# Two marks of a path search: a difference moved from GpSimd to a comparison on VectorE

### Which function is being tuned?

```python
D = _pairwise_euclidean(small, large)          # 1500 x 56 distances for each of 8 sequences
# cost of every cell
r = d_ij + jnp.minimum(jnp.minimum(up, left), diag)
# walk back from the last cell to the first
choice = jnp.argmin(jnp.stack([cd, cu, cl]))   # diagonal, up, left
...
expanded = jnp.zeros((T_large, d)).at[j_idx].add(small[i_idx])
```

### What does the change do?

GpSimd makes only the first difference of a block. The second mark is made by a float32 comparison on VectorE, next to the comparison of the first difference with zero, which is now 500 columns wide and no longer 1,000. Both stand behind step 1 of the block after the one that they belong to (for the first block behind step 8); before, the comparison of 1,000 columns stood behind step 0 of the block after that. VectorE's wait before the ring of minima is written again is gone, since GpSimd no longer reads that ring.

```diff
@@ GpSimd
                 t, n = CODES[k]
-                nc.gpsimd.tensor_tensor(three(gaps[k % 2][:, 0:N_B]), R_slot(t, n, 1, C), R_slot(t, n, 0, C), ALU.subtract)
-                nc.gpsimd.tensor_tensor(three(gaps[k % 2][:, N_B:2 * N_B]), R_slot(t + 1, n, 0, C),
-                                        three(mring[:, t % (2 * TB) * C:(t % (2 * TB) + n) * C]), ALU.subtract
+                nc.gpsimd.tensor_tensor(three(gaps[k % 2][:, 0:N_B]), R_slot(t, n, 1, C), R_slot(t, n, 0, C), ALU.subtract
                                         ).then_inc(s_gap, 1)
@@ signs_of(k), VectorE
                 ve.wait_ge(s_gap, k + 1)
                 if k >= 2:
                     ve.wait_ge(s_code, k - 1)
-                nc.vector.tensor_scalar(moves[k % 2][:, :], gaps[k % 2][:, :], 0.0, None, ALU.is_lt).then_inc(s_nv, 1)
+                t, n = CODES[k]
+                nc.vector.tensor_tensor(three(never_of(k)), R_slot(t + 1, n, 0, C),
+                                        three(mring[:, t % (2 * TB) * C:(t % (2 * TB) + n) * C]), ALU.is_lt)
+                nc.vector.tensor_scalar(left_of(k), gaps[k % 2][:, 0:N_B], 0.0, None, ALU.is_lt).then_inc(s_nv, 1)
@@ the loop over the steps, VectorE
                 if t >= 1:
                     ve.wait_ge(s_scan, t)
-                if t % TB == 0 and t >= 2 * TB:
-                    ve.wait_ge(s_gap, min(t // TB - 1, SIDE))
                 nc.vector.tensor_tensor(m, R_slot(t, 1, 1, C), R_slot(t, 1, 0, C), ALU.min)
...
-                if t % TB == 0 and 2 * TB <= t < (SIDE + 2) * TB:
-                    signs_of(t // TB - 2)
+                if t == 2 * TB - 2:
+                    signs_of(0)
+                if t % TB == 1 and 2 * TB <= t < (SIDE + 1) * TB:
+                    signs_of(t // TB - 1)
```

More of the change, by code:

```diff
@@ L329, in build_gated_layers @@
         s_scan = sem("column_scanned")
-        s_gap = sem("moves_compared")
+        s_gap = sem("left_differences_ready")
         s_nvl = sem("last_not_left_marks_ready")
```

### What did one profiled run look like?

How to read it: one execution, slowest core, us unless ns; L and a number is a source line. 1 busy time by engine, 2 the same in 40 slices (tenths; PEclk the granted TensorE clock), 3 DMA queues, 4 the chain that set the end, 5 groups by cost and what they waited for, 6 DMA issues and landing times.

```text
span 513.1 us, 10171 instructions
## 1 busy us (share of the span) xinstructions
PE 422.1 (82%) x4013; PEld 252.1 (49%) x4013; DVE 369.7 (72%) x967; ACT 255.5 (50%) x442; POOL 91.3 (18%) x123
## 2 busy tenths in 40 slices
PE   8998777886888887100888899999999999989996
PEld 5444334444565673000334466666666666654443
DVE  7768999997666786866686888988889884462222
ACT  4565866765222681100103456666666667645443
POOL 1013333311000001777330000210210210200000
PEclk9999999989999999655789999999999999999999
DMA  7600574435423003992161005384483482000000
GB/s 279 248 0 24 176 211 133 141 125 146 131 60 114 9 1 71 221 234 83 50 150 36 1 3 113 71 181 92 93 182 83 102 273 59 1 1 1 0 1 18
DMA packets 28941, 50.28 MB, mean 98 GB/s; under 512 B 2470, under 2 KB 18622, under 8 KB 28894
## 3 DMA queue, kind: packets, MB, share of 16 engines
q1 hardware_dynamic: 27070, 45.96, 33.4%
q0 software_dynamic: 1536, 3.67, 2.9%
q10 hardware_dynamic: 288, 0.00, 0.0%
HBM read 39.96 MB, written 9.45 MB: 96 GB/s over the span
## 4 chain that ended last, share of the span: by engine, by line
PE 47%; DVE 31%; issue 10%; POOL 7%; ACT 2%; DMA 2%; DVEq 0%; POOLq 0%
PE banks L1635 7%; PE banks L1611 7%; POOL arena L569 7%; PE banks L1666 5%; PE banks L1708 5%; DVE work L1271 5%; DVE mx L1034 5%; PE banks L1723 4%; DVE arena L1245 4%; DVE arena L1295 2%; PE banks L1328 2%; DVE mx L1042 2%; PE banks L1479 2%; DVE work L1240 2%; PE banks L1332 2%
## 5 line engine op out<-in xcount | busy, mean ns | idle before, releaser
L1034 DVE TENSOR_REDUCE mx<-banks 112x1 f32<-112x500 f32 x168 | 107.1, 675 | 16.2 <-PE banks L1611 16.0
L777 ACT ACTIVATE arena<-banks 128x896 f32<-128x896 f32 x96 | 87.9, 917 | 48.1 <-PE banks L1666 47.5
L1350 PE MATMUL banks<-steps,one 128*128 128x500 f16 (+1 forms) x188 | 53.3, 377 | 33.9 <-DVE hcol L982 33.9
L1635 PE MATMUL banks<-arena 128*32 128x112 f32 (+1 forms) x1536 | 57.1, 265 | 1.5 <-ACT arena L777 0.8
L1611 PE MATMUL banks<-ctxT,arena 96*112 96x500 bf16 x144 | 54.7, 393 | 3.8 <-DVE mx L1034 1.1
L1635 PEld LDWEIGHTS banks<-arena 128*32 128x32 f32 (+1 forms) x1536 | 33.7, 109 | 21.5 <-issue 18.9
L1271 DVE SCALAR_TENSOR_TENSOR work<-twice,banks,arena 128x202 f32<-128x202 f32 x68 | 29.5, 434 | 18.6 <-PE banks L1479 18.6
L1350 PEld LDWEIGHTS banks<-steps,one 128*128 128x128 f16 x188 | 19.0, 103 | 48.0 <-issue 38.4
L1245 DVE TENSOR_TENSOR_SCAN arena<-work,arena 128x100 f32<-128x100 f32 x70 | 37.2, 531 | 7.3 <-ACT work L640 5.0
L1666 PEld LDWEIGHTS banks<-arena,ctxT 99*128 99x128 bf16 (+1 forms) x576 | 37.5, 103 | 9.9 <-issue 2.1
L1666 PE MATMUL banks<-arena,ctxT 99*128 99x112 bf16 (+1 forms) x576 | 41.2, 213 | 0.0
(11 more groups left out here) (272 smaller groups left out, 734.0 us busy)
## 6 DMA issues: line engine op xcount, KB each, us to landing
ctxT<-key_parts SPq DMA_DIRECT2D x36, 375.0 KB, 7.0
key_parts<-arena SPq DMA_DIRECT2D x32, 281.2 KB, 3.0
ctxT<-in_ctx_T SPq DMA_DIRECT2D x12, 500.0 KB, 8.8
arena<-key_parts SPq DMA_DIRECT2D x12, 375.0 KB, 7.8
ctxT<-in_ctx_nat SPq DMA_DIRECT2D x5, 750.0 KB
arena<-in_ctx_nat SPq DMA_DIRECT2D x3, 750.0 KB
arena<-in_L_ffn_W SPq DMA_DIRECT2D x1, 2048.0 KB, 9.7
arena<-in_fold_w SPq DMA_DIRECT2D x1, 768.0 KB, 5.9
```

The lines of the kernel that those rows point to most:

```text
L777: nc.scalar.activation(Pt[0:rows, g % 2, :].rearrange("p (a n) -> p a n", a=2), banks[0:rows, 2 + 2 * (g % 2):4 + 2 * (g % 2), 0:HQ // 2], ...
L1034: nc.vector.tensor_reduce(mx3[:, b % 2, u // NPIECE, u % NPIECE:u % NPIECE + 1], ps[k % 2][0:2 * NJ, 0:PIECE], AX_X, ALU.max).then_inc(s_m ...
L1350: nc.tensor.matmul(bank[:, 0:cols], one16[:, :], steps16[:, 0:cols], start=True, stop=True, skip_group_check=True)
L1635: last = nc.tensor.matmul(ps[6 + b % 2][q:q + 32, o:o + 2 * NJ], vals[0:rows, v0:v0 + 32], Pt[0:rows, g % 2, 2 * t * NJ:2 * (t + 1) * NJ], ...
```

### What were the times without the change?

| what | value |
| --- | --- |
| time of the profiled execution | 514.87 us |
| its span in the trace | 513.1 us |
| granted TensorE clock, mean | 0.949 |
| busy: PE, DVE, ACT, POOL | 422.1, 369.7, 255.5, 91.3 us |
| chain that ended last: PE, DVE, issue, POOL | 47%, 31%, 10%, 7% |
| chain from 40 to 150 us, by line: L1245, L1271, L1240, L1241, L1213 | 17.3%, 12.0%, 9.4%, 8.0%, 4.1% |
| idle time of DVE before L1245 from 45 to 145 us | 3.4 us, of which 1.4 behind ACT L640 |
| POOL L541 and L542, x12 each | 12.3 and 14.4 us busy |

### Faster or slower?

New time over old: 0.9963, so close to no change.

The kernel after takes 512.07 us (median of 10 runs, 511.49 to 513.61), the kernel before beside it 514.15 us (10 runs, 513.69 to 514.97). The ratio is 0.9963, 95% interval 0.995 to 0.9975: faster by 2.08 us. The profiled execution after took 511.63 us, its span is 509.9 us.

The account below looks back on a forecast made before the run. VectorE was taken to bound the kernel from about 40 to 120 us. Per block -0.69 - 0.32 + 0.58 + 0.19 = -0.24 us, ten blocks -2.4, first two +0.3, about 2.1 us gained: 512.5 us, range 511.2 to 514.2.

Parts of the forecast that it names:

- What held the kernel up: First column scan of a block: GpSimd's second difference costs the chain 0.69 us per block, and this goes away.
- What the new work costs: VectorE, per block: new comparison about 0.58 us on the chain, halved comparison with zero 0.19 in place of 0.32.
- The first two blocks: No scan of codes covers the first difference; VectorE gains 0.45 us of work each, partly hidden: +0.3 us in all.
- That all of it reaches the end: Behind the last scans: key copies, stores and path hops hang on them, so about 2.1 us should reach the end.
- The sum: Whole kernel: -2.4 us from ten blocks, +0.3 us from the first two, about 2.1 us at the end.
- The way to the other side: Remaining difference still holds up a scan, the 0.69 us stays, about 519.5 us; chance of slower 0.09.

### Why the prediction came true, step by step

**What held the kernel up: right, and this is the main cause of the result.** A column scan is the third of VectorE's three instructions in each of the 70 steps; five steps are a block. The prediction said that the second difference on GpSimd lengthens the first column scan of a block from 0.42 to 1.11 us and that taking it away gives back 0.69 us per block. Before the change ten scans took 1.10 to 1.15 us, each beside that difference, and one 0.77; after it all 70 take 424 to 429 ns. With the second difference put back alone, unread, the first scan took 1.10 to 1.15 us again, the block 6.48 us and not 5.78, and the kernel 519.68 us and not 512.07. With the place of the comparisons changed alone, and VectorE's wait for the ring of minima gone, the kernel took 514.54 us, which is the time before (ratio 0.9998, 0.9987 to 1.0009).

**What the scan waits for.** It ends a fixed time after GpSimd's instruction in every arrangement: 99.22 after 99.00 in the kernel before, 86.03 after 85.81 with the two differences swapped, 84.43 after 84.21 with the one difference started a step later. That is 0.22 us each time, and 0.21 to 0.23 for every scan that was held up in the six profiles, whatever the difference reads and whichever step it meets. So the scan waits for the instruction as a whole; it isn't slowed in proportion.

All differences read the ring of costs, which the column scan reads and writes, so by the experiments alone the cause could still be that both engines are at one tile. Later in the kernel before GpSimd works on a tile that VectorE doesn't touch (L580), while VectorE first subtracts a PSUM input from an SBUF one (L919) and then squares an SBUF tile (L920):

```profile
259.41 1.08 POOL L580 TENSOR_SCALAR_AFFINE_SELECT work<-work 24x1024 bf16<-24x1024 bf16 x1
259.79 0.27 DVE L919 TENSOR_TENSOR xc<-xT,banks 128x112 f32<-128x112 f32 x1 [0.74 <-PE banks L1310]
260.09 0.53 DVE L920 TENSOR_TENSOR xsq<-xc 128x112 f32<-128x112 f32 x1
```

The square takes 0.27 us elsewhere and here 0.53; it ends 0.13 us after GpSimd's instruction. In the six profiles it took 0.34 to 0.77 us at this place, as GpSimd's instruction had started earlier or later, and ended 0.13 or 0.14 us behind it each time. So no shared tile is needed. The subtraction, with one input from PSUM, started 0.38 us into the same GpSimd instruction and took its usual 0.27. And a GpSimd instruction that only writes, a memset, held up nothing: a hop of the path (L1271, which reads two SBUF tiles and one value per lane from PSUM) began and ended inside it and took 0.43 us, as all 68 of its kind did.

```profile
123.49 1.45 POOL L549 MEMSET arena<- 128x768 f32 x1 [18.46 <-DMA key_parts<-arena]
124.11 0.43 DVE L1271 SCALAR_TENSOR_TENSOR work<-twice,banks,arena 128x202 f32<-128x202 f32 x1 [0.27 <-PE banks L1479]
```

The Trainium skill, "SBUF — State Buffer", section "SBUF: two separate sides", states the rule that fits: GpSimd and a VectorE instruction with two SBUF inputs (against a GpSimd instruction that reads SBUF) lock a shared pair of ports for a whole instruction, and the one that comes second fully blocks. The pairs of ends agree with it, the square too. The size differs a little: a scan that did nothing while it was blocked would end 0.43 us after GpSimd and not 0.22. The column scan reads minima and distances, both in SBUF; the scan of codes reads one input from SBUF and one from PSUM, and it took 1.18 us with GpSimd beside it and 1.18 without. By that rule it should not be held up, and the trace agrees.

**What the new work costs: right, by two errors that cancel.** Forecast were 0.58 us for the new comparison and 0.19 for the halved comparison with zero, from start to start, in place of 0.32; the timeline after has 0.57 (96.74 to 97.31) and 0.20 (97.31 to 97.51). The chain pays 0.12 or 0.13 us less in both kernels: the next minimum starts 0.46 us behind the start of a column scan, a comparison already 0.35 behind it. From scan to scan the two cost 0.65 us after (97.87 - 96.39 = 1.48, less the 0.83 of a bare step), and the wide one cost 0.19 before (1.02, less 0.83, behind step 65). The difference is 0.46 us either way. The block got 0.24 us shorter, as forecast, and ten blocks 2.40 us.

**The first two blocks: a loss as forecast, but too large a one.** Forecast was a loss of 0.3 us, as no scan of codes covers GpSimd's difference there. From the scan of step 4 to that of step 14 the kernel after lost 0.13 us, since VectorE's wait for ScalarE ahead of the scan of step 10 hides most of the first pair of comparisons (it fell from 1.35 to 0.70 us). And it got 0.18 back behind step 65, where the last comparison with zero had stood, which wasn't counted in. Together this is a gain of 0.05; the term was missized by 0.35 us.

**That all of it reaches the end: right, but for a change of clock in one profile.** The prediction took for granted that the codes of the last blocks follow at the old pace. Between the last column scan and the first hop of the path the profile of the kernel after has 116.84 - 112.46 = 4.38 us, the one before 119.81 - 115.68 = 4.13. The rows by window show the granted clock in that stretch, before and after (window in us, its length, then busy us and count of PE, PEld, DVE, ACT, POOL, the granted clock, DMA share, GB/s):

```profile
115.70:119.80 4.10, 2.02 (x15) 1.54 (x15) 4.10 (x8) 0.52 (x1) 0.00 (x0) 1.00 0.06 18
```

```profile
112.50:116.80 4.30, 2.67 (x13) 2.27 (x14) 4.19 (x8) 0.04 (x1) 0.00 (x0) 0.67 0.01 2
```

The granted clock was 1.00 before and has a mean of 0.67 after. TensorE stood idle 2.84 us ahead of the first product of codes there (1.92 before), and that product of 404 columns took 0.50 us, 0.33 before. VectorE waits for these codes, which is where 0.25 us went. It is no fixed cost of the change: in the profiles of the four experiments the stretch is 4.14 us and the product takes 0.33, also in the two in which TensorE had stood idle as long, 2.79 us (comparisons moved alone) and 2.84 (difference started a step later).

**The sum.** A gain of 2.1 us was forecast, and the medians are 2.08 us apart. That they agree to 0.02 us is in part luck. Up to the last column scan the trace shows a gain of 2.40 + 0.05 = 2.45 us, since the loss at the edges was put 0.35 too high, and behind it the profiles differ by the 0.25 us of clock one way and by 0.23 the other. The interval of the ratio, 0.995 to 0.9975, is 1.3 to 2.6 us, which holds both 2.1 and 2.45. The time itself, 512.5 forecast and 512.07 measured, is off by 0.4 us because the forecast started from 514.64 us, the median of three runs, and ten runs have 514.15.

**The way to the other side: real, but not taken.** The prediction named as its strongest rival that the remaining difference holds up a scan after all, and put 519.5 us on it. With that difference started one step later the kernel took 518.75 us: the wait is 0.56 us per block and not 0.69, as this difference is the shorter one. With a wait of 0.69 us kept beside the new work, by the second difference put back, it took 519.68. So the gain hangs on where the difference falls: it starts 0.16 us into the scan of codes and lasts 1.02 us, and that scan takes 1.18.

### What carries over to other kernels?

Where one VectorE instruction takes two or three times as long as its equals, look at what GpSimd does in that moment and compare the two ends: here a helper instruction off the critical path cost 0.69 us of the chain in each block, more than the 0.45 us by which VectorE's own work grew when the mark was made there (0.77 us for 0.32, start to start). In these traces a GpSimd instruction that reads SBUF was free beside VectorE instructions that read PSUM for one input (the scan of codes, 1.18 us either way), and not beside those whose two inputs are in SBUF (column scan, minimum, square); place it by that, keep it shorter than its cover, and move to VectorE what doesn't fit.

### What was not expected of the hardware?

- The two differences are of equal width, but the one that reads the ring of minima takes longer: 1.14 to 1.18 us beside the scan of codes, against 1.02 us for the other one at the same place. Why is open.
- A scan that is held up ends 0.22 us after GpSimd's instruction by the profile, though it takes 0.43 us alone. Either part of its work is done while it waits, or GpSimd's recorded end is late; these runs don't tell.
- The minimum of 100 columns is held up as well as the scan, up to 1.02 us and not 0.26 (second difference put back, step 11), but it ends sooner behind GpSimd's instruction, 0.11 to 0.13 us and not 0.21 to 0.23.
- The other way round the price is small: where the first difference starts 0.04 us into a minimum, it takes 1.10 us and not 1.02.
